# Mask constants copied in larger pieces and in two steps, and the last groups' output chain reordered, in a cross-attention kernel

## The edit

The constant tiles become four times as wide (VectorE's cast writes the masks four times over), so that each piece of the constant DMAs is 1 KB and not 256 bytes. Before the first slot only the first pair of stacks gets its constants; the second pair gets them in slot 1, and TensorE waits for them in the slot of the first sequence of group 1. For the last two groups the numerators are issued right after the denominators, one slot earlier; for the last group the broadcast of the reciprocals is issued one slot earlier too. On VectorE the variance and the scales stand ahead of the output rest in a slot, and the output rests of the last four sequences run one sequence ahead.

```diff
@@ -146,8 +146,8 @@
         w_lo = [sb(f"w_lo{j}", [P, KT, H], F32R) for j in range(4)]
         bias_qk = sb("bias_qk", [P, 2, KT])
         bias_parts = sb("bias_parts", [P, 2 * H], BF16)
-        ones_bf = sb("ones_bf", [P, P], BF16)
-        masks_bf = sb("masks_bf", [MASK_N, 2, P], BF16)
+        ones_bf = sb("ones_bf", [P, GT], BF16)
+        masks_bf = sb("masks_bf", [MASK_N, 2, G, P], BF16)
         half = sb("half", [P, G])
         id_bf = sb("id_bf", [P, P], BF16)
         tail_kq = sb("tail_kq", [P, NT], BF16)
...
@@ -336,18 +336,19 @@
             sp.wait_ge(pool_const, 1)
             sp.dma_start(bias_parts[0:3, :], bias_parts1.rearrange("a m f -> a (m f)")).then_inc(bias_parts_in, 16)
 
-            sp.wait_ge(masks_done, 1)
-            for j in range(2):
+            def fill_constants(j):
+
                 for m, stack in enumerate((stack_q[j], stack_k[j])):
                     for rows, blocks in ((slice(SLOTS, MASK_ROW, ROW_STEP), slice(0, D)),
                                          (slice(MASK_ROW, SHIFT_ROW), slice(D, MASK_N))):
-                        dst = stack[rows, :, :].rearrange("p h (b t) -> p (h b) t", t=P)
-                        src = masks_bf[blocks, m, :].unsqueeze(1).to_broadcast([blocks.stop - blocks.start, NH * G, P])
-                        sp.dma_start(dst, src).then_inc(const_in, 16)
-            for j in range(2):
-                dst = stack_k[j][SHIFT_ROW:P, :, :].rearrange("p h (b t) -> p (h b) t", t=P)
-                src = ones_bf[0:2, :].unsqueeze(1).to_broadcast([2, NH * G, P])
-                sp.dma_start(dst, src).then_inc(const_in, 16)
+                        src = masks_bf[blocks, m, :, :].rearrange("p b t -> p (b t)").unsqueeze(1)
+                        sp.dma_start(stack[rows, :, :],
+                                     src.to_broadcast([blocks.stop - blocks.start, NH, GT])).then_inc(const_in[j], 16)
+                sp.dma_start(stack_k[j][SHIFT_ROW:P, :, :],
+                             ones_bf[0:2, :].unsqueeze(1).to_broadcast([2, NH, GT])).then_inc(const_in[j], 16)
+
+            sp.wait_ge(masks_done, 1)
+            fill_constants(0)
 
             def fill_stack(s, g, tensor):
 
...
@@ -357,6 +358,22 @@
                 wait(sp, st_ready, s.chunks(NC * G * (g - 1)), True)
                 for slot, m in enumerate((Q_PARTS, K_PARTS)[tensor]):
                     sp.dma_start(stack[slot:MASK_ROW:ROW_STEP, :, :], part(g, tensor, m)[:]).then_inc(stack_in[tensor][g % 2], 16)
+
+            def numerators(s, g):
+
+                wait(sp, o_lo_done, s.seqs(G * (g - 1)), True)
+                for a in range(CH):
+                    sp.dma_start(o_all[g % 2][P // 2 * (a % 2):P // 2 * (a % 2 + 1), a // 2, :],
+                                 o_raw[g % 2][2 * D * a:2 * D * a + D, :, :]).then_inc(num_in, 16)
+
+            def broadcast(s, g):
+
+                wait(sp, recip_out, s.at(16 * (g + 1), 32), True)
+                wait(sp, mult_done, s.seqs(G * (g - 1)), True)
+                for a in range(CH):
+                    src = recip_dram[g % 2].rearrange("(a r) -> a r", a=CH)[a]
+                    sp.dma_start(recip_all[g % 2][P // 2 * (a % 2):P // 2 * (a % 2 + 1), a // 2, :],
+                                 src.unsqueeze(0).to_broadcast([D, NC * GT])).then_inc(recip_in, 16)
 
             def slot(s):
                 n, r = s.n, s.n % G
...
@@ -375,6 +392,8 @@
                     wait(sp, shift_done, s.seqs(b + 1), True)
                     sp.dma_start(stack_q[b // G % 2][SHIFT_ROW:P, :, tok(b)],
                                  shift[:, b % 2, :]).then_inc(shift_in[b % 2], 16)
+                if n == 1:
+                    fill_constants(1)
                 if r == 2 and s.has(g, NG):
                     wait(sp, c_lo_done, s.groups(g), True)
                     sp.dma_start(cT_raw[:], cT_v[:, :, bass.ds(t0, GT)]).then_inc(cT_in, 16)
...
@@ -391,23 +410,18 @@
                     wait(sp, o_evac, s.seqs(G * (g + 1)), True)
                     wait(sp, recip_done, s.groups(g), True)
                     sp.dma_start(den[:], o_raw[g % 2][D:P:2 * D, :, :]).then_inc(den_in, 16)
+                    if g >= NG - 2:
+                        numerators(s, g)
                 if r == 1 and s.has((n - 5) // G, NG):
                     fill_stack(s, (n - 5) // G, 1)
                 g = (n - 14) // G
-                if r == 2 and s.has(g, NG):
-                    wait(sp, o_lo_done, s.seqs(G * (g - 1)), True)
-                    for a in range(CH):
-                        sp.dma_start(o_all[g % 2][P // 2 * (a % 2):P // 2 * (a % 2 + 1), a // 2, :],
-                                     o_raw[g % 2][2 * D * a:2 * D * a + D, :, :]).then_inc(num_in, 16)
-
+                if r == 2 and s.has(g, NG - 2):
+                    numerators(s, g)
+                if r == 2 and g == NG - 1:
+                    broadcast(s, g)
                 g = (n - 15) // G
-                if r == 3 and s.has(g, NG):
-                    wait(sp, recip_out, s.at(16 * (g + 1), 32), True)
-                    wait(sp, mult_done, s.seqs(G * (g - 1)), True)
-                    for a in range(CH):
-                        src = recip_dram[g % 2].rearrange("(a r) -> a r", a=CH)[a]
-                        sp.dma_start(recip_all[g % 2][P // 2 * (a % 2):P // 2 * (a % 2 + 1), a // 2, :],
-                                     src.unsqueeze(0).to_broadcast([D, NC * GT])).then_inc(recip_in, 16)
+                if r == 3 and s.has(g, NG - 1):
+                    broadcast(s, g)
 
                 g = (n - 23) // G
                 if r == 3 and s.has(g, NG):
...
@@ -477,8 +491,8 @@
 
                 b = s.n - LB
                 g = b // G
-                if c == 0 and s.n == LB:
-                    pe.wait_ge(const_in, 16 * 10)
+                if c == 0 and s.n in (LB, LB + G):
+                    pe.wait_ge(const_in[b // G], 16 * 5)
                 if c == 0 and b % G == 0:
                     for tensor in range(2):
                         dmas = 16 * STACK_DMAS[tensor]
...
@@ -701,7 +715,7 @@
             dve.wait_ge(bias_step, 3)
             dve.tensor_tensor(bias_parts1[:, 2, :], bias_rest, bias_parts1[:, 1, :], ALU.subtract).then_inc(bias_step, 1)
             dve.wait_ge(mask_in, 32)
-            dve.tensor_copy(masks_bf[:], masks_f).then_inc(masks_done, 1)
+            dve.tensor_copy(masks_bf[:], masks_f.unsqueeze(2).to_broadcast([MASK_N, 2, G, P])).then_inc(masks_done, 1)
             for j, raw in enumerate(w_raw):
                 dve.wait_ge(w_hi_done, j + 1)
                 dve.tensor_tensor(w_lo[j][:], raw, w_hi[j][:].bitcast(F32), ALU.subtract).then_inc(w_lo_done, 1)
...
@@ -796,8 +810,7 @@
                 wait(dve, recip_out, s.at(16 * g, 32))
                 dve.reciprocal(recip[:], den[:]).then_inc(recip_done, 1)
 
-            def out_rest(s):
-                b = s.n - LW
+            def out_rest(s, b):
                 wait(dve, o_hi_done, s.seqs(b + 1))
                 dve.tensor_tensor(o_lo[b % 2][:], o_all[b // G % 2][:, :, tok(b)], o_hi[b % 2][:].bitcast(F32),
                                   ALU.subtract).then_inc(o_lo_done, 1)
...
@@ -815,14 +828,16 @@
                     row_max(s, 1)
                 if s.has(n - 1, NB):
                     wait(dve, rest_done, s.seqs(n))
-                if s.has(n - LW, NB):
-                    out_rest(s)
                 if r == 0 and s.has((n - 20) // G, NG):
                     variance(s, (n - 20) // G)
+                if r == 1 and s.has((n - 21) // G, NG):
+                    scales(s, (n - 21) // G)
+                first = NB - G
+                for b in ((n - LW,) if n - LW < first else (first, first + 1) if n - LW == first else (n - LW + 1,)):
+                    if s.has(b, NB):
+                        out_rest(s, b)
                 if r == 1 and s.has((n - 5) // G, NG):
                     key_masks(s, (n - 5) // G)
-                if r == 1 and s.has((n - 21) // G, NG):
-                    scales(s, (n - 21) // G)
                 if s.has(n - 1, NB):
                     second_part(s)
                 if scored:
```

More of the change, by code:

```diff
@@ L225, in build @@
         w_in = sem("w_in")
-        const_in = sem("const_in")
+        const_in = [sem(f"const_in{j}") for j in range(2)]
         bias_qk_in = sem("bias_qk_in")
@@ L463, in project_v @@
                     wait(pe, v_evac, s.at(b // 2, RING // 2))
-                pe.matmul(dst, ones_bf[:], bias_parts[:, 0:H], start=True, stop=False)
+                pe.matmul(dst, ones_bf[:, 0:P], bias_parts[:, 0:H], start=True, stop=False)
                 for j in range(6):
@@ L545, in project_out @@
                 dst = misc_bank[:, 0:H]
-                pe.matmul(dst, ones_bf[:], bias_parts[:, H:2 * H], start=True, stop=False)
+                pe.matmul(dst, ones_bf[:, 0:P], bias_parts[:, H:2 * H], start=True, stop=False)
                 for j in range(6):
```

## The computation

```python
Q = relu(x @ Wq + bq); K = relu(ctx @ Wk + bk); V = relu(ctx @ Wv + bv)
# split in 16 heads of d = 16
scores = einsum('hbqd,hbkd->hbqk', Q_, K_) / d ** 0.5
scores = where(sum(K, -1) == 0, NEG, scores)      # keys that are all zero
scores = where(tril == 0, NEG, scores)            # causal
out = einsum('hbqk,hbkd->hbqd', softmax(scores), V_)
out = x + relu(out @ Wo + bo)
return (out - mean(out)) / (std(out, ddof=1) + 1e-8)
```

## The kernel as it stood

| what | value |
|---|---|
| time, median of 3 runs (lowest to highest) | 979.42 us (979.0 to 980.96) |
| the profiled execution: its own time | 981.83 us |
| the profiled execution: span of its trace | 980.1 us |
| busy: TensorE / VectorE / ScalarE / GpSimd | 93% / 73% / 69% / 59% |
| TensorE busy in the first and the last two of 40 slices | 20%, 60% and 50%, 20% |
| mean granted TensorE clock | 0.97 of full speed |
| share of the chain of waits: TensorE, DMA, SyncE's queue | 78%, 8%, 6% |

### Profiler output for the unedited kernel

How to read it: one execution, slowest core, us unless ns; L and a number is a source line. 1 busy time by engine, 2 the same in 40 slices (tenths; PEclk the granted TensorE clock), 3 DMA queues, 4 the chain that set the end, 5 groups by cost and what they waited for, 6 DMA issues and landing times.

```text
span 980.1 us, 34940 instructions
## 1 busy us (share of the span) xinstructions
PE 909.8 (93%) x12162; PEld 754.1 (77%) x12162; DVE 716.8 (73%) x1901; ACT 677.2 (69%) x1157; POOL 577.3 (59%) x500
## 2 busy tenths in 40 slices
PE   2679999999999999999999999999999999999852
PEld 1468878888888888888888888888888888887742
DVE  3356767787778888787877787878778787877842
ACT  2237757777777777777777777777777777776742
POOL 5555556656666666666656666666656666663111
PEclk9799999999999999999999999999999999999975
DMA  6776868888888788898878888898888888977452
GB/s 137 171 197 183 236 170 232 218 245 242 236 222 227 223 224 237 223 250 226 238 215 226 216 236 228 243 239 227 231 222 228 221 238 225 255 206 193 117 122 73
DMA packets 149601, 208.31 MB, mean 213 GB/s; under 512 B 33775, under 2 KB 67630, under 8 KB 149551
## 3 DMA queue, kind: packets, MB, share of 16 engines
q1 hardware_dynamic: 149550, 207.64, 79.8%
HBM read 68.19 MB, written 17.83 MB: 88 GB/s over the span
## 4 chain that ended last, share of the span: by engine, by line
PE 78%; DMA 8%; SPq 6%; issue 3%; DVE 2%; POOL 1%; ACT 1%; POOLq 0%; ACTq 0%; DVEq 0%
PE qk_bank L453 19%; PE pv_bank L516 11%; PE st_bank L502 11%; PE s_bank L488 10%; PE misc_bank L549 8%; PE v_bank L467 8%; DMA stack_q<-shift 4%; SPq L359 4%; PE s_bank L491 3%; PE st_bank L505 3%; PE misc_bank L546 2%; PE misc_bank L525 2%; DMA den<-o_raw 2%; PE v_bank L464 1%; DMA recip_all<-recip_dram 1%
## 5 line engine op out<-in xcount | busy, mean ns | idle before, releaser
L646 ACT ACTIVATE probs<-st_bank,key_bias 128x512 f32<-128x512 f32 x512 | 324.0, 684 | 212.4 <-PE st_bank L505 208.5
L733 DVE TENSOR_REDUCE row_shift<-s_bank 128x4 f32<-128x512 f32 x512 | 338.2, 682 | 128.7 <-PE s_bank L491 125.5
L502 PE MATMUL st_bank<-stack_q,stack_k 128*128 128x128 bf16 x2048 | 176.6, 221 | 7.8 <-DMA stack_q<-shift 7.3
L488 PE MATMUL s_bank<-stack_k,stack_q 126*128 126x128 bf16 x2048 | 175.7, 219 | 4.9 <-DMA stack_k<-k_part 4.6
L516 PE MATMUL pv_bank<-probs,v_aug 128*32 128x128 f32 x4096 | 167.7, 279 | 5.6 <-ACT o_raw L660 4.7
L502 PEld LDWEIGHTS st_bank<-stack_q,stack_k 128*128 128x128 bf16 x2048 | 128.8, 98 | 50.5 <-issue 32.6
L488 PEld LDWEIGHTS s_bank<-stack_k,stack_q 126*128 126x128 bf16 x2048 | 142.8, 97 | 6.5 <-issue 5.5
L944 POOL TENSOR_TENSOR o_all<-o_all,recip_all 128x256 f32<-128x256 f32 x128 | 95.2, 747 | 73.3 <-DMA recip_all<-recip_dram 73.3
L927 POOL TENSOR_TENSOR rest<-proj,k_part 128x512 f32<-128x512 f32 x64 | 74.5, 1164 | 87.3 <-DVE k_part L721 87.3
L935 POOL TENSOR_TENSOR q_part<-rest,q_part 128x512 bf16<-128x512 f32 x64 | 74.2, 1159 | 81.1 <-DVE q_part L726 81.1
L491 PE MATMUL s_bank<-tail_qk,id_bf 128*128 128x152 bf16 x512 | 118.7, 232 | 0.0
(11 more groups left out here) (93 smaller groups left out, 1981.4 us busy)
## 6 DMA issues: line engine op xcount, KB each, us to landing
stack_q<-q_part SPq DMA_DIRECT2D x192, 256.0 KB, 4.7
stack_k<-k_part SPq DMA_DIRECT2D x192, 256.0 KB, 4.4
xT_raw<-xT SPq DMA_DIRECT2D x32, 512.0 KB, 4.3
cT_raw<-cT SPq DMA_DIRECT2D x32, 512.0 KB, 4.1
x_rows<-x SPq DMA_DIRECT2D x32, 512.0 KB, 3.7
o_all<-o_raw SPq DMA_DIRECT2D x128, 128.0 KB, 4.2
recip_all<-recip_dram SPq DMA_DIRECT2D x128, 128.0 KB, 2.6
out<-z SPq DMA_DIRECT2D x32, 512.0 KB, 3.3
```

The costliest lines, as they stand in the source:

```text
L488: pe.matmul(s_bank[c % 2][:, (h % CH) * P:(h % CH + 1) * P], stack_q[g % 2][0:SHIFT_ROW, h, tok(b)], stack_k[g % 2][0:SHIFT_ROW, h, tok(b) ...
L502: pe.matmul(st_bank[c % 2][:, (h % CH) * P:(h % CH + 1) * P], stack_k[g % 2][:, h, tok(b)], stack_q[g % 2][:, h, tok(b)], start=(h % CH == ...
L646: act.activation(probs[:, c, :], st_bank[c % 2][:], ACT.Exp, bias=key_bias[:, b % RING:b % RING + 1], scale=D ** -0.5).then_inc(exp_done, 1)
L733: dve.tensor_reduce(row_top[:, b % 2, CH * c:CH * c + CH], s_bank[c % 2][:].rearrange("p (h k) -> p h k", k=P), AX.X, ALU.max).then_inc(ma ...
```

## On the chip

New time over old: 0.989, so faster.

| kernel | median of its runs, us | ratio to before, 95% interval |
|---|---|---|
| before | 980.19 (979.0 to 982.71, 4 runs) | |
| whole change | 971.85 (967.19 to 972.86, 4 runs) | 0.989 [0.9867, 0.9912] |

The change saves 1.1%: by the ratio 980.19 x 0.011 = 10.8 us, with an interval of 8.6 to 13.0; the two medians of the table lie 8.3 us apart. The span of the profiled execution fell from 980.1 to 971.1 us.

A forecast was written before the change was run, and what follows sets the result against it. TensorE was taken as the limit over most of the span (busy 93%), so only gaps at both ends could be given back: 4 + 0.7 + 1 + 3 = 8.7 us of 979.4, predicting 970.5 us, range 966.5 to 975.

The forecast's parts named there:

- 4 us at the start: Before the first scores: about 4.6 us of GpSimd idling removed, less 0.5 us for the wider mask cast; net about 4 us.
- 3 from output rests: At the end: output projections wait no more for statistics and rest, about 1.1 us for each of three sequences.
- 1.7 from issuing the last groups' numerators and broadcast earlier: At the end: moved DMAs let GpSimd start group 30 some 0.7 us earlier and save 1 us for group 31.
- The mechanism: At the start: second group's xT load leaves SyncE's queue sooner, so GpSimd loses its 4.60 us idle before that group's split.
- The price for the wider cast: On VectorE ahead of the weight splits: the mask cast, 0.28 us before, writes four times the output, estimated 0.5 us more.
- The head start: After the start: what is given back there, about 4 us, should stay, since TensorE has no slack after it.
- five copies ahead of the load, in a quarter of the pieces: SyncE's queue at the start: the load then leaves about when the first split ends, about 4.6 us less.
- beside nothing urgent: Start, slot 1: the other five constant copies run while the first group is projected, delaying nothing urgent; no cost counted.
- The case against: Strongest way to no gain: 1 KB copies cost four times as much, second five crowd first stack fills; ends at 980 us.
- the numerators' issue would go under the wait for the denominators for nothing: Group 31: issues from 948.36 go under that wait; 1 of 3.2 us counted, as the reciprocals' DRAM trip must still pass.
- the group before the last, where 0.7 us was forecast: Group 30: numerators, 3.23 us of issue, leave the place just ahead of its broadcast; GpSimd should start some 0.7 us earlier.

## Afterwards

### Why the sum held and its terms did not

The prediction of 970.5 us (966.5 to 975) met a measured 971.85, 1.1% less than before. Its terms were 4 us at the start, from constants copied in larger pieces and in two steps, 3 from output rests (`o_lo`, the low part of the split product) one sequence ahead, and 1.7 from issuing the last groups' numerators and broadcast earlier: 8.7 us in all (979.4 - 8.7 is 970.7, near the 970.5 stated), where the ratio gives 10.8 (8.6 to 13.0) and the medians differ by 8.3. By the timed runs the start gave about 7; by the traces the rests gave 2.75 and the moved DMAs next to nothing. That the total came out near the forecast is in part luck: what the start gave above its term made up for the term that failed.

**Main cause: the constant copies no longer hold up the first groups, and that gave more than 4 us.** With the part at the start alone the kernel took 975.12 us against 982.07 beside it, a ratio of 0.9928 (0.99 to 0.9955), or 7.1 us (4.4 to 9.8). The mechanism was as forecast: the load of the second group's x left SyncE's queue at 18.36 us and not at 30.08, and GpSimd's idle time of 4.60 us before that group's split was gone. The price for the wider cast was forecast at 0.5 us and measured 0.68 - 0.28 = 0.40 us.

The step that failed is the size. The prediction read the idle time from one trace, and that execution had a quick start. Two further traces with the same start, of kernels changed only at the end, idled 5.93 us there and began their scores at 58.92 and 57.84 us, not at 55.61. On the mean of three traces each, the first scores came at 57.46 us with the old start and at 53.07 with the new one (52.24, 53.14 and 53.84): 4.4 us. The head start stayed, as the prediction had it: at GpSimd's split for the last group the means are 859.02 and 853.92, 5.1 us apart, of which a stall in one of the old traces (below) makes about 1.2. These figures lie at the lower end of what the timed runs give; the rest of the 7.1 is within their uncertainty and not pinned to a line.

**Pieces or order.** The prediction took both as one: five copies ahead of the load, in a quarter of the pieces. By the timed runs most of it is the pieces'. With 1 KB pieces alone, all ten copies still in front, the ratio was 0.9932 (0.9901 to 0.9962); with the new order alone, in 256-byte pieces, 0.9984 (0.9966 to 1.0002). Yet with the order alone GpSimd's idle time was gone in full. So by the timed runs removing that idle time did not pay by itself, and why is open. With 256-byte pieces the second five constants held the queue until 31.96 us, but the stack copies that the first scores wait for were issued no later for it, at 35.85 us against 36.13 with larger pieces too. The first scores stood at 54.17, and three traces with both parts have 52.24 to 53.84. So whether the other five copies run "beside nothing urgent", as the prediction put it, is not shown in either form. The traces of pieces alone and of order alone do not settle it: both executions took 978.3 us, the first among the slowest of its kernel and the second among the quickest.

**The case against, that a 1 KB copy costs four times as much, was nearly true for the DMA engines.** They moved 104 GB/s in 256-byte pieces, as before, and 126 GB/s with all ten copies in 1 KB pieces, so each piece took an estimated 3.3 times as long (4 x 104 / 126). It did not turn the outcome: the ten issues held the queue from 12.33 to 26.79 us and not from 10.68 to 30.03, 14.5 us in place of 19.4, and the load behind them left at 26.84 and not at 30.08.

**Moved numerators and broadcast: 1.7 us forecast, next to nothing in the traces.** The whole change without these moves had the same ratio, 0.989 (0.9852 to 0.9928); that interval is too wide for 1.7 us, and the traces show the reason. The step that failed is that the numerators' issue would go under the wait for the denominators for nothing. The write of the reciprocals to DRAM was then issued behind four numerator copies and landed 3.4 us after its issue, where it takes 1.4 us when it goes first. The broadcast needs that write, so it was issued 7.36 us after the denominators in place of 6.61, and what its own issue then saved (2.44 us in place of 3.32) only made up for that: 12.02 us from the denominators to the first product with the moves, 12.14 without; in all, 11.89 and 12.02 in two traces with them, 12.09 to 12.35 in six without. The Trainium skill (DMA: Bandwidth & Descriptors, section "Two DMAs through the same engine are not ordered") says that within one queue of one DMA engine the descriptors start in order; the later landing behind the numerators agrees with it. For the group before the last, where 0.7 us was forecast, there was no gain either: its broadcast was still issued only after the shift copy of that slot, 9.06 us after the denominators with the move and 9.17 before it. The numerators had not been what held it.

**Output rests one sequence ahead: 3 us forecast, 2.75 read from the traces.** In the last four sequences each projection was to wait no more for the statistics and the rest of the sequence before. From the first residual of the last four sequences to the last it took 7.26 us and not 10.01. With this new order on VectorE alone the kernel took 977.66 us, against 982.07 beside it, a ratio of 0.9951 (0.9927 to 0.9975), or 4.8 us (2.4 to 7.2). Each projection started behind the residual that frees its bank. The changed order on VectorE has two halves, rests one sequence ahead, and variance and scales ahead of the rest; no run parts them. The second half acts here too: GpSimd's square root for group 30, which stands between its first and second product of group 31, idled 1.07 us for VectorE before the change and not at all after it. One of the three steps still took 2.88 us, where the others took 2.19: ScalarE normalises the group before between two of its splits, and the rest on VectorE waits for that.

**What the pair of traces seemed to say and did not.** The distance between the trace of the kernel before and that of the whole change grows from 3.4 us at the first scores to 8.1 in the loop's last slots. A late shift copy in the trace before, at 132 us, with 1.79 us of idle time on TensorE and a lower granted clock right after it, makes 3.7 of these 4.7 us. Two other traces with the same start are without it, so nothing shows that the change spares it, and the difference of two spans, 9.0 us, is not a sum of the change's effects.

### What to carry to other kernels

Copies of constants that stand at the head of a queue are paid by the first load behind them: larger pieces in a quarter of the number shortened that from 19.4 to 14.5 us here, though the bytes moved only a fifth faster; most of it is that rate (19.4 x 104 / 126 = 16.0, an estimate). Before a DMA is moved forward under a wait, look at what that puts it in front of: here the small write that the next step needs went behind 512 KB of numerators. A gain read from an idle gap of one trace carries the chance of that execution; a second trace of the same code gave 5.93 us where the first had 4.60.

### What the runs showed of the hardware

Copies from SBUF to SBUF moved 104 GB/s in 256-byte and 126 GB/s in 1 KB pieces, with the DMA engines busy 80% and 88% of the time. A 32 KB write to DRAM landed 1.4 us after its issue in six traces, and after 3.4 and 3.5 us in the two where four copies of 128 KB were issued just ahead of it. One idle stretch of 1.79 us on TensorE was followed by matmuls of 0.63 us where the same ones had taken 0.40, for about 3 us: the granted clock was at its lower level of 1.2 GHz there (0.50 of full speed from 134.0 to 137.1 us of the trace before). In the last four sequences TensorE runs at that level for most of the time (0.50 of full speed from 943 to 970 us in the trace after); in one trace it was at 0.97 of 2.4 GHz for 3 us of them, and the stretch took 11.05 us in place of 12.12.
